# Second norm, feed-forward and third norm in two token halves, with the feed-forward weights streamed twice

### What is the reference?

```python
x = x + _L0_xattn_ref(_layernorm(x, axis=-1), ctx_4096, Wq, Wk, Wv, Wo)           # 16 heads of 96, 4 KV heads
x = x + _L0_ffn_ref(_layernorm(x, axis=-1), W, b, A, B, gate_w, gate_b)
x = x + _L1_xattn_ref(_layernorm(x, axis=-1), ctx_4096, conv_w, bn_gamma, bn_beta)
x = x + _L1_ffn_ref(_layernorm(x, axis=-1), A, B, Wr, br)

# _L0_ffn_ref
out = jnp.einsum('bsd,od->bso', hidden_states, W) + b        # W is 2048 x 2048
scores = x @ gate_w.T + gate_b                               # 4 gates choose rank 8, 16, 32 or 64
sel = x @ A[:r].T @ B[:, :r].T                               # r of the chosen gate
# _L1_xattn_ref, per batch and channel position
mask = top-k of the context over the 100 tokens (k = 60)
crucial = mask * x;  subcrucial = (1 - mask) * x
maps = max and mean over the tokens of both; a convolution of 7 taps along the 2048 channels,
a batch norm, relu and sigmoid give the two factors that gate the features
```

### What was edited?

`y_tok` holds the normalised tokens by half, and the features `yf` are laid out by half too. The helpers `half_*` do the sums, the root, the rows of reciprocals and the normalisation for one half (`n` = 0, 1 for norm 2, 2, 3 for norm 3). Half 0 of norm 2 runs beside the output projection of half 1. The feed-forward has 32 blocks of 48 + 3 matmuls, half 0 first; weights `W` are loaded and split a second time for half 1. Norm 3 and the features of half 0 run beside the feed-forward of half 1, those of half 1 behind it. The matmul loops of these stages are unrolled.

```diff
 # TensorE
+            for m in range(J):
+                if m == 5:
+                    half_sums(0)
+                if m == 6:
+                    half_tokens(0)
+                if m == 7:
+                    half_rstd_rows(0)
+                pe.wait_ge(acc_evac, ACC3B + m - 1)
+                pe.wait_ge(w_lo, N_OB + m + 1)
+                for j in range(QB):
+                    mm = output_step(1 + 2 * (m % 2), w16[2][:, m % 2], oT, j)
+                mm.then_inc(acc_done, 1)
...
+            def ff_main(q, between):
+                h, m = divmod(q, J)
+                pe.wait_ge(w_lo, N_F + q + 1)
+                if q:
+                    pe.wait_ge(acc_evac, ACC4 + max(q - 3, 0))
+                for j in range(J):
+                    if j in between:
+                        between[j]()
+                    for l, r in HI_LO:
+                        mm = nc.tensor.matmul(acc[:, q % 4, 0:NH_TOK], w16[3][:, q % 2, l, j, :], y_tok[:, h, j, r, :],
+                                              start=(j == 0 and (l, r) == (0, 0)), stop=False)
+                mm.then_inc(main_done, 1)
...
+            down_product(0, acc[0:NR + NG, 2, 0:NH_TOK], {6: lambda: half_sums(1)})
+            ff_main(0, {0: lambda: half_tokens(1), 6: lambda: gate_turn(0), 10: lambda: half_rstd_rows(1)})
+            ff_main(1, {0: lambda: level_turn(0), 4: lambda: level_rows(0)})
             pe.wait_ge(lowlo_ready, 1)
             pe.wait_ge(up_lo, 2)
+            ff_ranks(0)
+            ff_ranks(1)
+            BETWEEN = {J - 5: {4: lambda: gate_turn(1), 12: lambda: level_turn(1)}, J - 4: {2: lambda: level_rows(1)},
+                       J: {6: lambda: half_sums(2), 14: lambda: half_tokens(2)}, J + 1: {2: lambda: half_rstd_rows(2)}}
+            for q in range(2, 2 * J):
+                if q == J:
+                    pe.wait_ge(lowlo_ready, 2)
+                ff_main(q, BETWEEN.get(q, {}))
+                ff_ranks(q)
+                if q == J - 6:
+                    pe.wait_ge(ylo_ready, 3 * J)
+                    down_product(1, pvo[0:NR + NG, 0:NH_TOK], {})
+            half_sums(3)
+            half_tokens(3)
+            half_rstd_rows(3)
 # the DMA queue
+            for q in range(2, J - 2):
+                stream_w(q)
+            sp.wait_ge(lowlo_ready, 2)
             sp.dma_start(mask[:, :, :], m_dram.rearrange("p j b t -> p j (b t)")).then_inc(mask_loaded, 16)
+            for q in range(J - 2, 2 * J):
+                stream_w(q)
 # VectorE
+            for q in range(2 * J):
+                half_output(q)
+                half_squares(2 + q // J, q % J)
...
+                elif 2 <= q < 2 * J - 2:
+                    weight_lo(N_F + q + 2, q % 2, 3)
+                for j in late_norm(q):
+                    half_normal(1, j)
...
+                for k in features_in(q):
+                    half_normal(2, k)
+                    if k:
+                        feature_max(k - 1)
+            feature_max(J - 1)
+            half_variance(3)
+            weight_lo(N_L + 1, 1, 3)
+            half_rstd_diag(3)
+            for k in range(J):
+                half_normal(3, k)
+                if k:
+                    feature_max(J + k - 1)
+            feature_max(2 * J - 1)
```

`features_in(q)` gives one feature block to each `q` from 16 to 29, and two to `q` = 17 and 23. At the start, the query weight blocks 2 and 3 are loaded ahead of the stores of `y` and `q`, and the low part of block 3 is made before the first searches instead of behind them:

```diff
+            for par in range(2):
+                sp.wait_ge(w_lo, par + 1)
+                load_block(a["wq"], 2 + par, par)
+            for l in range(2):
+                sp.wait_ge(ylo_ready, J)
+                sp.dma_start(y_dram[l], y[:, :, l, :]).then_inc(y_stored, 16)
             query_moves(0)
             query_moves(1)
...
             sort_first()
+            weight_lo(3, 1, 1)
             search(QUERY_LEVELS[0])
             search(QUERY_LEVELS[1])
```

More of the change, by code:

```diff
@@ L729, in _ @@
             acc_s, acc_q, sq, xc, yt = ln[3]
[L731 to L758, removed]
@@ new lines, in half_add @@
+            def half_add(n, j):
+                pool.wait_ge(acc_evac, (ACC3B, ACC3B + j + 1, ACC4 + j + 1, ACC4 + J + j + 1)[n])
+                if j:
+                    total = acc_s[:, half(n % 2)]
+                    if j > 1:
+                        pool.wait_ge(half_sum[n % 2], n // 2 * (J - 1) + j - 1)
+                    elif n > 1:
+                        pool.wait_ge(var_ready, n)
+                    nc.gpsimd.tensor_tensor(total, total if j > 1 else x_half(0, n), x_half(j, n), ALU.add)\
+                        .then_inc(half_sum[n % 2], 1)
@@ new lines, in half_low, with masked_feature @@
+            def half_low(n, j):
+                pool.wait_ge(yhi_ready, J + J * n + j + 1)
+                nc.gpsimd.tensor_tensor(y_tok[:, n, j, 1, :], yth[:, j % 2, :], y_tok[:, n, j, 0, :],
+                                        ALU.subtract).then_inc(ylo_ready, 1)
+            def masked_feature(k):
+                h, j = divmod(k, J)
+                pool.wait_ge(yt_ready, 3 * J + k + 1)
+                if k > 1:
+                    pool.wait_ge(sf_ready, k - 1)
+                    pool.wait_ge(cf_max, k - 1)
+                    pool.wait_ge(cf_sum, k - 1)
+                    pool.wait_ge(sf_max, k - 1)
+                    pool.wait_ge(sf_sum, k // 2)
+                nc.gpsimd.tensor_tensor(yth[:, j % 2, :], mask[:, j, half(h)], yf[:, h, j, :], ALU.mult)\
+                    .then_inc(cf_ready, 1)
+                pool.wait_ge(cf_ready, k + 1)
+                nc.gpsimd.tensor_tensor(sf[:, j % 2, :], yf[:, h, j, :], yth[:, j % 2, :], ALU.subtract)\
+                    .then_inc(sf_ready, 1)
@@ new lines, in _ @@
+            for j in range(J):
+                half_add(0, j)
+            for m in range(J):
+                half_add(1, m)
+                for j in early_norm(m):
+                    half_low(0, j)
+            for j in range(2):
+                half_low(1, j)
+            for q in range(2 * J):
+                half_add(2 + q // J, q % J)
+                for j in late_norm(q):
+                    half_low(1, j)
+                if q == J:
+                    pool.wait_ge(mask_loaded, 16)
+                for k in features_in(q):
+                    masked_feature(k)
@@ L759, in _ @@
+            for k in range(J, 2 * J):
+                masked_feature(k)
             pool.wait_ge(zeroed, 7)
@@ L976, in _ @@
             act.wait_ge(m_stored[1], NB * 32)
[L978 to L989, removed]
@@ L1002, in _ @@
[L1002 to L1012, removed]
@@ new lines, in feature_sums @@
+            def feature_sums(k):
+                h, j = divmod(k, J)
+                for kind in range(2 - j % 2):
+                    act.wait_ge((cf_ready, sf_ready)[kind], k + 1)
+                    if kind:
+                        act.wait_ge(cf_sum, k + 1)
+                    elif k % 2:
+                        act.wait_ge(sf_sum, k // 2 + 1)
+                    elif k:
+                        act.wait_ge(cf_sum, k)
+                    src = (yth, sf)[kind]
+                    for b in range(NB // 2):
+                        ins = nc.scalar.activation(
+                            spill[:, b * NQ:(b + 1) * NQ], src[:, j % 2, b * NQ:(b + 1) * NQ], ACT.Copy,
+                            accum_out=maps[:, 1, kind, j + 1, h * NB // 2 + b:h * NB // 2 + b + 1])
+                    ins.then_inc((cf_sum, sf_sum)[kind], 1)
@@ new lines, in _ @@
+            split_o(0)
+            for m in range(J):
+                if m < J - 1:
+                    split_o(m + 1)
+                for j in range(4 * m, 4 * m + 4) if m < 4 else ():
+                    half_square(0, j)
+                if m == 2:
+                    act.wait_ge(down_loaded, 16)
+                    nc.scalar.activation(down16[:, 0, :, :], down32[:, :, :], ACT.Copy, scale=WS).then_inc(down_hi, 1)
+                if m == 3:
+                    up_part(slice(0, NR), 1)
+                if m == 4:
+                    up_part(slice(NR, NR + 1), 2)
+                if m == 5:
+                    half_mean_square(0)
+                    up_part(slice(NR + 32, NR + 33), 3)
+                if m == 6:
+                    half_root(0)
+                for j in early_norm(m):
+                    half_high(0, j)
+                if m == J - 1:
+                    split_f(0)
+                    split_f(1)
+                half_square(1, m)
@@ new lines, in _ @@
+            half_mean_square(1)
+            half_root(1)
+            for j in range(2):
+                half_high(1, j)
+            split_f(2)
+            act.wait_ge(low_ready, 1)
+            nc.scalar.activation(low16[0:NR, 0, 0:NH_TOK], low32[0:NR, :], ACT.Copy).then_inc(lowhi_ready, 1)
+            act.wait_ge(map_zero, 1)
+            for q in range(2 * J):
+                half_square(2 + q // J, q % J)
+                if q == J - 5:
+                    act.wait_ge(low_ready, 2)
+                    nc.scalar.activation(low16[0:NR, 0, NH_TOK:NT], low32[0:NR, :], ACT.Copy).then_inc(lowhi_ready, 1)
+                if q == 0:
+                    split_f(3)
```

(203 more changed lines are left out.)

438 lines of the change are left out of this document (203 added, 235 removed).

### What did one profiled run look like?

The page is one execution under the profiler, slowest core; times in us unless marked ns, Lnnn a source line. Parts: engine busy times, 40 slices in busy tenths (PEclk is TensorE's granted clock), DMA queues, the critical chain, the costliest instruction groups (busy, mean ns, idle before and its releaser), DMA issues.

```text
span 2269.4 us, 33347 instructions
## 1 busy us (share of the span) xinstructions
PE 2039.6 (90%) x11696; PEld 1166.0 (51%) x11696; DVE 1628.9 (72%) x4311; ACT 689.9 (30%) x1403; POOL 672.9 (30%) x554
## 2 busy tenths in 40 slices
PE   6899999999999999999999999899796999992177
PEld 3455555555555555555555555455453555551023
DVE  7887787888878878978788788587357432227774
ACT  5222203224223232242232322233233211115670
POOL 4200203224233242242243332222234100115590
PEclk8999999999999999999999999999897999995588
DMA  6644534324233252252243323553342211110002
GB/s 245 217 179 154 161 76 148 79 62 143 59 93 120 66 145 58 63 159 70 58 134 75 111 67 67 173 181 110 121 136 68 102 68 55 60 51 0 0 0 117
DMA packets 141233, 229.85 MB, mean 101 GB/s; under 512 B 69362, under 2 KB 94194, under 8 KB 136690
## 3 DMA queue, kind: packets, MB, share of 16 engines
q1 hardware_dynamic: 136500, 220.04, 31.1%
q0 software_dynamic: 4608, 8.20, 1.4%
HBM read 191.89 MB, written 26.21 MB: 96 GB/s over the span
## 4 chain that ended last, share of the span: by engine, by line
PE 74%; DVE 16%; issue 4%; POOL 2%; ACT 2%; DMA 1%; DVEq 0%; POOLq 0%; SPq 0%; ACTq 0%
PE acc L1137 17%; PE acc L1198 16%; PE acc L1211 11%; PE acc L1314 8%; PE acc L1223 6%; DVE over L1659 5%; PE stp L1272 5%; PE pvo L1287 4%; PE sco L1252 2%; POOL y L648 1%; PE sco L1298 1%; DVE maps L2040 1%; PE acc L1404 1%; DVE passed L1663 1%; DVE best L1624 1%
## 5 line engine op out<-in xcount | busy, mean ns | idle before, releaser
L1659 DVE TENSOR_SCALAR_CACHE_REDUCE over<-t,best 128x622 f16<-128x622 f32 x640 | 521.6, 852 | 0.9
L1137 PE MATMUL acc<-y,w 128*128 128x400 f16 x2496 | 428.3, 334 | 10.6 <-DVE w L1596 9.8
L1198 PE MATMUL acc<-c,wkv 128*128 128x411 f16 x2304 | 430.2, 340 | 7.3 <-DVE k_stage L1596 3.7
L672 POOL TENSOR_TENSOR p<-p,p 128x400 f16<-128x400 f32 (+1 forms) x224 | 217.8, 972 | 669.6 <-ACT p L908 669.2
L1137 PEld LDWEIGHTS acc<-y,w 128*128 128x128 f16 x2496 | 244.6, 98 | 191.7 <-DVE w L1596 11.4
L1211 PE MATMUL acc<-wkv,c 128*128 128x384 f16 (+1 forms) x1920 | 339.0, 328 | 0.0
L1198 PEld LDWEIGHTS acc<-c,wkv 128*128 128x128 f16 x2304 | 223.3, 98 | 187.2 <-issue 16.7
L906 ACT ACTIVATE p<-stp 128x400 f32<-128x400 f32 (+1 forms) x224 | 112.5, 502 | 644.5 <-PE stp L1272 641.7
L1211 PEld LDWEIGHTS acc<-wkv,c 128*128 128x128 f16 (+1 forms) x1920 | 186.5, 100 | 126.8 <-issue 13.2
L1752 DVE TENSOR_REDUCE head_max<-sco 100x1 f32<-100x822 f32 x128 | 129.3, 1010 | 73.0 <-PE sco L1252 72.3
L1596 DVE SCALAR_TENSOR_TENSOR w<-w,w 128x2048 f16<-128x2048 f32 x30 | 68.7, 2289 | 147.8 <-ACT w L821 147.8
(11 more groups left out here) (248 smaller groups left out, 2672.2 us busy)
## 6 DMA issues: line engine op xcount, KB each, us to landing
t<-ctx SPq DMA_DIRECT2D x64, 722.0 KB, 4.4
c<-ctx SPq DMA_DIRECT2D x128, 361.0 KB, 3.7
w_a<-wo SPq DMA_DIRECT2D x32, 768.0 KB, 4.3
w<-w SPq DMA_DIRECT2D x16, 1024.0 KB, 4.8
w<-wq SPq DMA_DIRECT2D x12, 1024.0 KB, 6.8
x<-x SPq DMA_DIRECT2D x4, 1600.0 KB, 11.9
latent_split<-y SPq DMA_DIRECT2D x2, 3200.0 KB, 20.3
out<-x SPq DMA_DIRECT2D x16, 400.0 KB, 2.4
```

What stands on the lines that cost most here:

```text
L672: nc.gpsimd.tensor_tensor(p16[0:w, k % 4, 1, :], p32[0:w, k % 2, :], p16[0:w, k % 4, 0, :], ALU.subtract).then_inc(plo_done, 1)
L1137: mm = nc.tensor.matmul(acc[0:rows, bank + h, 0:NH_TOK], wb[:, l, j, :], rhs[:, j, r, half(h)], start=(j == 0 and l == 0 and r == 0), stop ...
L1198: mm = nc.tensor.matmul(acc[:, K_BANK[m] + h, 0:SH], wkv[:, l, j, m * P:(m + 1) * P], c16[:, r, j, half(h, SH)], start=(j == 0 and l == 0 ...
L1659: nc.vector.tensor_scalar(over[:, side, :], t32[:, 2 * (q % TR) + side, NQ:NC], lst[:, side, probe:probe + 1], None, ALU.is_gt, ALU.add, a ...
```

### How fast was the old version?

| what the profile of before shows | value |
|---|---|
| median time of 3 runs | 2275.9 us |
| time of the profiled execution | 2271.49 us |
| its span | 2269.4 us |
| TensorE busy (matmul) | 2039.6 us, 90% |
| VectorE busy | 1628.9 us, 72% |
| ScalarE, GpSimd busy | 689.9 us, 672.9 us, 30% each |
| chain that ended last | TensorE 74%, VectorE 16%, issue 4% |
| TensorE, 1720 to 1740 us | busy 12.63 of 20 us, granted clock 0.60 |
| TensorE, 2080 to 2120 us | busy 0, granted clock 0.50; VectorE busy 40 of 40 us |
| a feed-forward weight block, 1024 KB | 4.8 us from issue to landing (median) |
| a store of `y` to DRAM, 3200 KB | 20.3 us from issue to landing |
| `weight_lo` of 2048 columns on VectorE | 2.3 us |
| VectorE on 128x800 float32 | 0.97 to 1.00 us |
| GpSimd on 128x800 float32 | 1.70 to 1.89 us |
| ScalarE high part of a weight block (2048 columns) | 1.9 us |

### What did the forecast say?

TensorE was taken to bound the kernel up to 2049 us, except where a norm needs all tokens, then VectorE until the convolution. Gains of 74 us less losses of 3, 6 and 3 left net 62: 2214 us, between 2198 and 2237.

### Did it help?

Change in run time: -2.5%.

The changed kernel takes 2216.9 us (median of 4 runs, 2213.5 to 2220.3) beside 2273.9 us for the kernel before on the same chip (median of 4): the ratio is 0.9748, 95% interval 0.9731 to 0.9765. It is 57 us faster, 53 to 61 by the interval.

A forecast was written before the change was run, and what follows sets the result against it.

The forecast's parts named there:

- The gap of norm 2: Between output projection and feed-forward: of 50 us only two down products are TensorE work, so about 34 us go.
- the wait for ranks and gates: Between 1796.6 and 1802.9 us, in the feed-forward: the wait falls under the second weight block, 5 us less.
- Channel statistics: From 2049.1 us to the convolution: VectorE limits, only half the features stay behind the feed-forward, about 31 us saved.
- The projection: Output projection: the loop across ScalarE and VectorE takes some 6.7 us against 6.2 us a block, costing 3 us.
- The mask ahead of weight block 14: Feed-forward: the 3200 KB mask goes out ahead of a block TensorE wants some 14 us later; 6 us lost.
- The second feed-forward half: Feed-forward of half 1: split, normalisation, masking and sums take nearly the 8.6 us of each block, costing 3 us.
- The start: At the start, TensorE waits for query block 3 until 103 us; of the 9.5 us about 4 are kept.
- The other side: Feed-forward: each of 32 weight blocks 2.5 us late, 80 us go, kernel takes 2282 us; chance of slower 0.03.

The follow-up runs named there:

- the new start alone: Kernel before, with only query weight blocks 2 and 3 loaded ahead of the stores and block 3's low part made before the first searches: 2270.1 us, ratio 0.9977.

### Why was the prediction right?

**The main cause.** The kernel is 57 us faster because work of the other engines, during which TensorE stood still or ran at a lowered clock, now runs beside TensorE's matmuls of the other token half. Two runs put a price on the two places: with the features of half 0 put back behind the feed-forward the kernel took 2253.0 us, 35 us more; with norm 2 of half 0 put back behind the projection it took 2240.0 us, 22 us more. The kernel before with the new start alone gained 5 us (2 to 8). Together 62 us, where 57 (53 to 61) were measured; the prices need not add up, and no run takes away the overlap of half 1 of norm 2 with the feed-forward by itself. With only half 0 put back, it brought nothing net: from the projection's end to the end of the feed-forward that run took 336.0 us, and the kernel before 336.8. The matmul count is unchanged. Of the 51 us between the traces 46 are idle time of TensorE; the other 5 are busy time (2039.6 and 2034.4 us), as fewer matmuls ran behind a pause at a granted clock of 0.50.

**The forecast** was 2214 us, with 2198 to 2237; the median is 2216.9. The net gain of 62 us was near the 57 measured and the mechanism was right, but several terms were not, and it is partly luck that their errors cancel:

- *The gap of norm 2.* It said that of 50 us between projection and feed-forward only two down products stay, 34 us saved, and 5 us more from the wait for ranks and gates; against that 6 us for the mask and 3 us in the second feed-forward half: net 30 us. From the projection's end to the feed-forward's end the traces show 336.8 and 307.0 us, 29.8 less. That it agrees so well is luck. Around ranks and gates 8 us went, not 5: 6.3 us between the second weight block and the rank matmuls, and 2.1 us since the 12 rank matmuls behind the wait took 4.18 us at a granted clock of 0.50, where 6 of them take 1.02 us elsewhere. Late weights cost 7 us, not 9. Against that the prediction counted no TensorE time for the sums, root rows and gate turns of each half, which now stand between the matmuls of the weights: 12 groups of 0.35 to 0.94 us, some 7 us with what they overlap taken off.
- *Channel statistics.* It said 31 us from a stretch of 82.5 us, as half the features stay behind and VectorE limits them (its own 40 and 10 us for what stays would leave 32). The trace shows 49.3 us, 33 saved, with VectorE busy 44.05 of them. Without the overlap, but with the same half-wide operations, the stretch took 85.5 us: the overlap is the cause, not the width.
- *The projection.* This is the term that was mis-sized: 3 us were set down, 12.8 measured (99.5 to 112.3 us). The loop of ScalarE's high part, VectorE's low part, two normalised blocks and the residual was named, at 6.7 us a block; it is 7.34. The part that the loop lacked is 0.8 us in VectorE's low part, 2.56 us instead of 1.76 while GpSimd makes its two subtractions; with these made by VectorE it was 1.76 again. TensorE waits 6.5 us for weights there, 5.9 of them before the last six blocks. 2.1 us more go to waits for the variance and the rows of half 0, and 2.6 us are its own matmuls of sums and rows inside the projection; both were put at nothing. The last 1.6 us are about what the blocks behind a wait take longer, 6.25 us and not 6.1, in nine of them. With norm 2 of half 0 moved behind, the last ten blocks took 6.1 us each.
- *The mask ahead of weight block 14.* 6 us were forecast, all of it as waiting, from the store of a like size. The late block cost 6.2 us, but only 3.4 us of that were waiting: behind the wait TensorE's clock was granted at 0.50 for the next 5.3 us, and the 48 matmuls took 10.91 us in place of 8.29. So the size was right with part of the cause missing. With half of the mask there TensorE waited 1.0 us, its clock stayed at 1.00, and the block cost 1.2 us.
- *The second feed-forward half.* 3 us of loss were forecast, as the loop of split, normalisation, masking and sums nearly fills 8.6 us. It fits: TensorE waited once, for 0.4 us, and lost some 0.7 us in all; with the features taken out, second norm and feed-forward together were only 1.3 us shorter.
- *The start.* 4 us were forecast. TensorE's waits for the query weights fell from 9.8 to 6.8 us. The trace of the changed kernel reaches the projection only 0.5 us earlier, which looks like a miss; but the start alone, on the kernel before, took 2270.1 us against 2275.8, a gain of 2 to 8 us.

**The other side** had each of 32 weight blocks 2.5 us late, now that one is due every 8.6 us and not every 17.3. The blocks were late twice, with 3.7 us of waiting in all and some 7 us with the lowered clock behind it: a 1024 KB block lands in 4.8 us, high and low part take 1.9 and 2.3 us, and with two buffers a block has twice 8.6 us for that.

### What carries over to other kernels?

Where a norm makes the matmul engine wait for a pass over all rows, half of the rows can take the norm beside the other half's matmuls, at the price of streaming the weights twice. It paid here, where the DMA share rose from 0.18 to 0.35 and the other engines had slack in each block. A wait of TensorE costs more than its length where the granted clock falls behind it (6.2 us for a wait of 3.4 us here). Sum for each block the loop that goes from engine to engine, and not each engine's busy time alone: in the projection VectorE, ScalarE and GpSimd were each busy for less than the stage, and the loop of VectorE and ScalarE, 7.3 us with what GpSimd's work beside it adds, still set the pace. A gain of a few microseconds ahead of a long stage can't be read from one trace of each kernel; time it.

### What did the runs show of the hardware?

- VectorE's 128x1536 operation with both inputs in SBUF takes 1.76 us alone and 2.56 us when it starts 0.9 us after GpSimd began two subtractions that last 1.85 us. The extra 0.8 us is about the 0.95 us of GpSimd's work still to come, and the profile shows it as busy time of VectorE, not as idle. In the same blocks an operation on 128x400 with one input in PSUM (`sco`) and one in SBUF takes 0.58 us beside a GpSimd add; one of the same size and inputs takes 0.56 us while GpSimd is idle. The Trainium skill, "SBUF — State Buffer", section "Who interferes with whom", says that a VectorE instruction with two SBUF inputs contends with a GpSimd instruction that reads SBUF, and one with at most one SBUF input, outside the 2-port modes, does not. Both readings here agree with that.
- A 1024 KB load asked for right behind a 3200 KB load in the same queue was used 13.3 us after it was asked for, behind 1600 KB 10.6 us, and 4.8 us is its usual landing.
- ScalarE's sum with an accumulator over 100 elements shows as 0.27 us and a read of 0.19 us, but the pairs start 0.27 us apart: the read overlaps the sum ahead of it and the one behind it, and the two durations must not be added.
- TensorE's granted clock was 0.50 for 5.3 us behind a wait of 3.4 us and 1.00 after that; it was 1.00 behind a wait of 1.0 us at the same place. In the first 5.33 us it did 17 matmuls of 128x400, in the next 5.40 us 33.
